# A gated recurrence in chunks of four steps: where its coefficients are summed, and into which PSUM bank

## What was changed

A chunk's first coefficients (for its step 0, 384 columns) keep bank psC0 for themselves. Those for steps 1 (256 columns) and 2 (128) lie side by side in psC1 and are summed by one matmul of 384 columns in slot 0. The matmul for step 0 of the next chunk is issued in slot 2, behind that slot's blocks, and not in slot 3. The one in slot 1 is gone. The semaphore counts follow.

```diff
--- before.py
+++ after.py
@@ -430,7 +430,7 @@
     kept_by_dve = lambda k: k - kept_by_act(k)
     levels = [*range(1, 12), 12, "12 near", *range(13, NCH)]
     level_no = lambda n, a=None: levels.index("12 near" if (n == 12 and a == 1) else n) + 1
-    pieces_before = lambda j, i: 3 * j + i
+    first_made, rest_made = (lambda j: 2 * j + 1), (lambda j: 2 * j + 2)
     used_before = lambda t: 3 * (t // CH) + min(t % CH, 3)
     t_items = lambda n: -(-nblocks(SETS[n][-1]) // 4)
     t_before = lambda n: sum(t_items(m) for m in range(1, n))
@@ -454,7 +454,8 @@
 
         n = CH - 1 - i
         a = 2 * NB * 2 * (0, 3, 5)[i]
-        return PK[:, j % 2, a:a + 2 * NB * 2 * n], psC[i % 2][:, 0:2 * NB * 2 * n]
+        at = 2 * NB * 2 * (0, 0, 2)[i]
+        return PK[:, j % 2, a:a + 2 * NB * 2 * n], psC[min(i, 1)][:, at:at + 2 * NB * 2 * n]
 
     def decayed(n):
 
@@ -487,7 +488,7 @@
                     at = lambda k: slice(CH * k, CH * k + (n - 1) * (CH + 1) + 1, CH + 1)
                     link(pool.tensor_tensor(flat[:, :, at(l), :], flat[:, :, at(l - 1), :], a_[:, :, l:CH, :], ALU.mult))
                 if j >= 2:
-                    pool.wait_ge(coef, pieces_before(j - 1, 0))
+                    pool.wait_ge(coef, rest_made(j - 2))
                 for i in range(CH - 1):
                     n = CH - 1 - i
                     out = piece(j, i)[0].rearrange("p (m b k t) -> p m k t b", m=2, k=2, t=n)
@@ -580,11 +581,11 @@
 
         @block.tensor
         def _(pe):
-            def coefficients(j, i):
-
-                src, dst = piece(j, i)
+            def coefficients(j, half):
+
                 pe.wait_ge(terms, j + 1)
-                pe.matmul(dst, ones[:, :], src, start=True, stop=True).then_inc(coef, 1)
+                pe.matmul(psC[half][:, 0:3 * P], ones[:, :], PK[:, j % 2, half * 3 * P:(half + 1) * 3 * P],
+                          start=True, stop=True).then_inc(coef, 1)
 
             released = []
 
@@ -722,15 +723,12 @@
                     coefficients(j, 1)
                     if j:
                         turn_own(j - 1)
-                if i == 1:
-                    pe.wait_ge(updated, used_before(t))
-                    coefficients(j, 2)
                 if t in at_slot:
                     make_blocks(at_slot[t])
+                if i == 2 and j + 1 < NCH:
+                    pe.wait_ge(updated, used_before(CH * j + 1))
+                    coefficients(j + 1, 0)
                 if i == 3:
-                    if j + 1 < NCH:
-                        pe.wait_ge(updated, used_before(t))
-                        coefficients(j + 1, 0)
                     prefix(j + 1)
                     if j + 1 < NCH:
                         boundary(j + 1)
@@ -839,7 +837,7 @@
             for t in range(NS):
                 j, i = divmod(t, CH)
                 n = CH - 1 - i
-                bank = psC[i % 2]
+                bank = psC[min(i, 1)]
                 A_, B_ = bank[:, 6 * 64:7 * 64], bank[:, 7 * 64:8 * 64]
                 u = U[:, :, cols(t)]
                 in_tiles = lambda x: x.rearrange("p m (c s) -> p m c s", s=4)
@@ -849,18 +847,19 @@
                 dve.tensor_tensor(in_tiles(u), X[:, :, :, K_, :, t],
                                   in_tiles(SUR.unsqueeze(1).broadcast_to((P, 2, NB))), ALU.mult).then_inc(u_ready, 1)
                 if n:
-                    dve.wait_ge(coef, pieces_before(j, i) + 1)
+                    dve.wait_ge(coef, rest_made(j) if i else first_made(j))
                     dve.wait_ge(u_ready, t + 1)
-                    c = bank[:, 0:64 * 2 * n].rearrange("p (m b k t) -> p m b k t", m=2, k=2, t=n)
+                    flat = piece(j, i)[1]
+                    c = flat.rearrange("p (m b k t) -> p m b k t", m=2, k=2, t=n)
                     link(dve.tensor_tensor(A_.rearrange("p (m b) -> p m b", m=2), c[:, :, :, Q_, 0], u, ALU.mult))
                     square(dve.tensor_tensor(nxt[:, :].rearrange("p (r s) -> p r s", s=4), x_of[:, :, Q_, :, t + 1],
                                              A_.rearrange("p (r s) -> p r s", s=4), ALU.subtract))
-                    d = bank[:, 0:64 * 2 * n].rearrange("p (r s k t) -> p r s k t", s=4, k=2, t=n)
+                    d = flat.rearrange("p (r s k t) -> p r s k t", s=4, k=2, t=n)
                     if n == 1:
                         link(dve.tensor_tensor(c[:, :, :, K_, 0], c[:, :, :, K_, 0], u, ALU.mult))
                         y, d = x_of[:, :, K_, :, t + 1], d[:, :, :, K_, 0]
                     else:
-                        whole = bank[:, 0:64 * 2 * n].rearrange("p (m b x) -> p m b x", m=2, b=NB)
+                        whole = flat.rearrange("p (m b x) -> p m b x", m=2, b=NB)
                         link(dve.tensor_tensor(whole, whole, u.unsqueeze(3).broadcast_to((P, 2, NB, 2 * n)), ALU.mult))
                         y = x_of[:, :, Q_, :, t + 2:t + 1 + n]
                         mark(dve.tensor_tensor(y, y, d[:, :, :, Q_, 1:], ALU.subtract))
```

## The computation

```python
def step(carry, inp):
    fH, sH, nS = carry
    k_t, v_t, q_t, af_t, as_t, imp_t, pw_t, nu_t = inp
    pred = (einsum('bq,bqv->bv', q_t, fH) + einsum('bq,bqv->bv', q_t, sH)) * 0.5
    err = sum((v_t - pred) ** 2, axis=-1, keepdims=True)
    surprise = sigmoid(err / (SURPRISE_TEMP + 1e-06))
    ...
    fH = af * fH + (1 - af) * surprise * (k v - k (k fH))
    sH = a_s * sH + (1 - a_s) * upd_slow * surprise * (k v - k (k sH))
    ...
```

## Where the time went without the edit

| | before |
|---|---|
| time, median of 3 | 1315.32 us |
| profiled execution | 1313.44 us, span 1311.7 us |
| busy: PE, DVE, ACT, POOL | 1097.7, 793.1, 571.8, 616.1 us |
| recurrence, first to last error matmul | 122.5 to 406.0 us |
| L587 coefficient matmuls, min / median / max | 379 / 595 / 1007 ns, 96 in all (two to a piece) |
| L718 error matmuls, median | 402 ns, 128 in all |
| PE idle, waiting for the squares (L819), at the error matmuls | 127.2 us, 78 times (with its weight loads) |
| coefficient banks: PE idle, waiting for the updates (L868) | 11.6 us, 37 times |

### Profiler output for the unedited kernel

How to read it: one execution, slowest core, us unless ns; L and a number is a source line. 1 busy time by engine, 2 the same in 40 slices (tenths; PEclk the granted TensorE clock), 3 DMA queues, 4 the chain that set the end, 5 groups by cost and what they waited for, 6 DMA issues and landing times. The chain is left out here.

```text
span 1311.7 us, 30683 instructions
## 1 busy us (share of the span) xinstructions
PE 1097.7 (84%) x11152; PEld 821.4 (63%) x11152; DVE 793.1 (60%) x1782; ACT 571.8 (44%) x1693; POOL 616.1 (47%) x819
## 2 busy tenths in 40 slices
PE   5993787888885639999999999999727999999993
PEld 3451565666663336666666666666626888888883
DVE  1377565455436567777877778777755444454445
ACT  1441111111100118888888888888721222222222
POOL 2233966656414417777787777777476000000000
PEclk8986575756655859999999999999858999999997
DMA  3000000000002033000000000000630000000001
GB/s 96 0 0 1 1 2 2 3 2 2 2 2 68 1 90 72 23 18 16 24 16 19 21 16 24 16 18 8 65 32 1 1 1 1 0 0 0 1 1 64
DMA packets 58062, 24.04 MB, mean 18 GB/s; under 512 B 39168, under 2 KB 57920, under 8 KB 57984
## 3 DMA queue, kind: packets, MB, share of 16 engines
q1 hardware_dynamic: 57984, 22.96, 7.9%
HBM read 16.66 MB, written 2.10 MB: 14 GB/s over the span
## 5 line engine op out<-in xcount | busy, mean ns | idle before, releaser
L1376 POOL TENSOR_TENSOR E<-E,RI 128x512 f32<-128x512 f32 x256 | 263.6, 1040 | 100.2 <-DVE RI L1441 99.7
L1295 PE MATMUL psU<-AT,Z 128*64 128x256 f32 x1024 | 138.6, 391 | 6.9 <-DVE x L1437 6.2
L1946 DVE TENSOR_TENSOR up_early<-up_early,e 128x512 f32<-128x512 f32 (+1 forms) x68 | 46.7, 687 | 155.6 <-PE e L1860 147.5
L1913 ACT ACTIVATE up_early<-e 128x512 f32<-128x512 f32 (+1 forms) x68 | 40.6, 598 | 214.7 <-PE e L1860 214.7
L1468 POOL MEMSET ln3eps<- 128x1 f32 x1 | 0.1, 98 | 276.8 <-POOLq L1836 276.8
L1306 DVE COPY AT<-psA 128x512 f32<-128x512 f32 x128 | 88.5, 692 | 59.5 <-PE psA L1282 57.2
L1876 PE MATMUL e<-down_parts,HH 128*128 128x256 f32 (+1 forms) x544 | 108.9, 283 | 0.7 <-DVE HL L1925 0.7
L1860 PE MATMUL e<-XTH,UH 128*128 128x512 f32 (+1 forms) x256 | 101.2, 395 | 1.7 <-PEq L1615 1.6
L1860 PE MATMUL e<-XTH,UL 128*128 128x512 f32 (+1 forms) x256 | 100.3, 392 | 0.0
L1860 PE MATMUL e<-XTL,UH 128*128 128x512 f32 (+1 forms) x256 | 99.7, 389 | 0.0
L1282 PEld LDWEIGHTS psA<-ident,E 64*128 64x128 f32 x2048 | 73.5, 138 | 32.9 <-issue 22.7
(11 more groups left out here) (336 smaller groups left out, 3304.1 us busy)
## 6 DMA issues: line engine op xcount, KB each, us to landing
x_tok<-in_x_dram SPq DMA_DIRECT2D x2, 2048.0 KB, 8.4
XX<-x SPq DMA_DIRECT2D x64, 64.0 KB, 2.0
CC<-in_ctx_dram SPq DMA_DIRECT2D x64, 64.0 KB, 2.1
up_late<-in_L_ffn_w_up_dram SPq DMA_DIRECT2D x6, 512.0 KB, 8.4
down<-in_L_ffn_w_down_dram SPq DMA_DIRECT2D x1, 2048.0 KB, 8.9
out_dram<-x SPq DMA_DIRECT2D x4, 512.0 KB, 4.2
up_early<-in_L_ffn_w_up_dram SPq DMA_DIRECT2D x2, 512.0 KB, 10.7
nm_w<-in_L_attn_nm_w_dram SPq DMA_DIRECT2D x2, 128.0 KB, 5.0
```

Of the source, the lines that this page charges most:

```text
L1295: mm = pe.matmul(rows(psU, d)[:, :], Z[:, qa % 2, jb, h * HD:(h + 1) * HD], AT[:, (a + d) % RA, jb, :], start=ha == 0 and jb == 0, stop=ha ...
L1376: pool.tensor_tensor(E[:, k % RE, :, :], E[:, k % RE, :, :], RI[:, k % RE, :].unsqueeze(2).broadcast_to((P, 2, NKEY)), ALU.mult).then_inc( ...
L1913: act.activation(SG[0:rows(c), c % 2, :], bk[2 * (c % 2)][P - rows(c):P, :], ACT.Silu).then_inc(sg_ok, 1)
L1946: dve.tensor_tensor(h, SG[0:rows(c), c % 2, :], bk[2 * (c % 2) + (c < NC)][0:rows(c), :], ALU.mult)\
```

## Forecast, written ahead of the run

No engine full; a three-engine chain over 64 slots bounds the recurrence. Eight even chunks at about 0.4 us, seven odd at 0.9, two high-clock 0.4 more each, less 1 to 3: 8 us less, 1308 us, range 1302 to 1314.

## Timing with the edit

The kernel now needs 1.6% less time.

The kernel after took 1297.06 us, the median of 4 runs (1293.64 to 1301.04), against 1315.64 us for the kernel before in the same comparison (4 runs, 1312.19 to 1322.34). The medians differ by 18.6 us, 1.4%; the ratio is 0.9844, with a 95% interval of 0.9819 to 0.9870.

The account below looks back on a forecast made before the run.

Parts of the forecast that it names:

- how much of slot 1's gain VectorE would take away: Slot 1: VectorE's update and block copy become the limit in short sets, leaving 0.5 us there, 0.9 in long ones.
- slot 3 in odd chunks: Slot 3, odd chunks: about 0.6 us gained, as the VectorE subtraction awaited is not preceded by another.
- the first chunk: Chunk 0: 1 to 3 us lost, as chunk 1's terms may come late and hold up an error matmul.
- the clock: Recurrence: no term for a changed clock; only two chunks with a high clock in slot 0 counted 0.4 us more each.
- Slot 0: Slot 0: the longer matmul costs about 0.4 us at the low clock, nothing where the clock is high.
- Slot 1: Slot 1: without wait and 128-column matmul blocks start about 1.0 us sooner; 0.5 counted in short sets, 0.9 in long.
- Slot 2: Slot 2: 1.65 us of matmul hidden in 1.96 us idle, except four chunks with blocks, where slot 3 gives them back.
- Slot 3 in even chunks: Slot 3, even chunks: 0.3 us gained, as own reads wait for a VectorE subtraction despite 1.65 us less TensorE work.
- the forecast's way to a slower kernel: Slot 2, several chunks: late GpSimd terms plus slot 0's cost outweigh slot 1, ending at 1320 us; slower given 0.07.
- The sum: Whole kernel: even chunks about 0.4 us, odd 0.9, two high-clock chunks 0.4 more each, less chunk 0's 1 to 3: 8 us.
- The stages behind are untouched: Stages after the recurrence: claimed untouched by the change, with no term in the sum.

## Review

### Why the forecast had the right sign and less than half the size

The main cause of the 18.6 us: two coefficient matmuls that stood on the chain through TensorE no longer do. Measured from error matmul to error matmul, slot 1 fell from 59.9 to 46.3 us over 16 chunks (the matmul of 128 columns and its wait), and slot 3 from 136.9 to 122.5 us (the matmul of 384 columns, about 11 us of it, and a higher clock); slots 0 and 2 gave 5.2 and 5.8 us back. In this first pair of profiles the recurrence got 17.0 us shorter, the rest of the layer 4.7 us longer, and the executions differ by 12.4 us; in a second pair these are 24.7, 5.2 and 19.6 us. The 18.6 us of the medians lie between. Single changes confirm each. With a wait and an unread matmul of 128 columns put back into slot 1 of the kernel after, it took 1306.84 us (its ratio to before 0.9917 against 0.9844), and slot 1 grew by 10.1 us. With the two pieces merged into one matmul in slot 0, but the first coefficients of the next chunk left in slot 3, it took 0.9895 of the time before, and slot 3 stood at 136.7 us.

Four steps of the forecast failed, all to the same side: how much of slot 1's gain VectorE would take away (about 10 us forecast for slots 1 and 2 together, 14.0 measured), slot 3 in odd chunks (4.2 and about 7.2), the first chunk (1 to 3 us lost, 1.0 gained) and the clock, which stood in the sum at nothing (3 to 8 us). The odd chunks of the forecast are the second, the fourth and so on here; their slot 1 took 4.1 to 4.7 us before (the long chunks), that of the even ones 3.3 to 3.6 (the short ones). Point by point:

- Slot 0, forecast 0.4 us lost per chunk at the low clock, none at the high one: right. The sum over the chunks was +5.2 us, 0.42 or 0.43 in ten of them. The trace before has three later chunks with the high clock in slot 0 (2.35 to 2.37 us), where the sum counts two, and one of them ran low in the first profile after the change (2.35 to 3.03 us).
- Slot 1, forecast 1.0 us sooner blocks, of which 0.5 us is kept in short chunks and 0.9 in long ones, as VectorE's copy would then be the limit: the gain is real, but this step failed in its limit. A short chunk went from 3.31 to 2.35 us and its next slot only from 2.31 to 2.52; a long one from 4.07 to 3.11. So a long chunk kept the whole 1.0 us and a short one 0.75: with the merge alone slot 1 lost 15.9 us and slot 2 grew by 1.9, 14.0 us for both, where the forecast counted 10.
- Slot 2, forecast the 384 columns hidden in TensorE's idle 1.96 us, save in the four chunks with blocks: right where it was hidden (2.59 to 2.53 us); it cost 0.8 us in three of the four; the other chunk lost 1.8 us, at the low clock, and got 1.5 back in slot 3.
- Slot 3 in even chunks, forecast 0.3 us: right (6.68 to 6.42 us), as the own reads, the first reads of slot 3, wait for VectorE.
- Slot 3 in odd chunks, forecast 0.6 us: this step failed, the term was too small. It is given without a row. At the low clock, in the tenth chunk, the own reads began 1.94 us after the error matmul before and 0.77 us after it now, 1.17 us sooner; at the high clock 0.83 us sooner in the fourth (1.06 and 0.23) and 0.52 in the sixth (1.30 and 0.78). The second chunk gained 1.9. By the prices below the seven odd chunks gained 7.2 us, where 0.6 each makes 4.2.
- The first chunk, forecast 1 to 3 us lost to late terms from GpSimd: this failed too. TensorE did wait 1.57 us for GpSimd in slot 2, but before it had idled 1.87 us there for VectorE's square. The slot grew by 0.9 us (by 0.2 in the second profile, where the matmul ran at the high clock), slots 1 and 3 gave 0.9 and 1.0 back, and the chunk was 1.0 us faster. It was the only chunk in which a coefficient matmul had to wait for GpSimd, so the forecast's way to a slower kernel, such waits in several chunks, did not arise.
- The sum: for an odd chunk the terms as stated make 0.6 + 0.9 - 0.4 = 1.1 us, and the sum counts 0.9. It may have set the chunks with blocks in slot 2 lower, but doesn't say so; with 1.1 the forecast would have been 9.7 us less. In even chunks it counts 0.3 us where the ends that it quotes, 236.29 and 236.69, are 0.4 apart.
- The clock, which the forecast held fixed, failed too: the granted clock of the recurrence rose from 0.61 to 0.67 and 0.68. In the long chunks the reads run at either of two levels. In the twelfth chunk the same transposes took 1.1 us each in place of 1.9, and the clock gave about 3 us. That is so in three of the four profiles with the matmul moved and in none of the four without; with the merge alone this slot was 1.6 us shorter in all. If slot 3 is priced at equal clocks (six even chunks at 0.27 us, two odd ones at 1.17, two at 0.78, two more at 0.5 and 0.9, the first two chunks at 1.0 and 1.9, and one at 1.5 that only comes back from slot 2), 11.3 us come from the matmul alone. The profiles show 14.3 us and, between the second pair, 19.5. So the clock gives 3 to 8 us of the recurrence's gain, an estimate from these rows.

Was the higher clock bought by filling TensorE's idle slot 2? An unread matmul put there in the kernel before did raise the clock to 0.64 and made it 0.6% faster (0.9909 to 0.9964). But with those columns left out of the kernel after, in all chunks where they filled idle time, it took 0.9819 of the time before, no longer than the kernel after with them (0.9844 and 0.9828), and its recurrence took 265.3 us against 283.3 and 286.3 before. So the filling is not what the change lives on. As the rest of the layer was 5.7 us shorter in that profile than in those of after, up to about 4 us in the recurrence may still be the filling's (265.3 us against 266.3 and 261.6). What keeps the clock high in the long chunks was not isolated and stays open.

A part of the gain was lost again behind the recurrence. The rest of the layer took 910.6 us in both profiles of after, from the last error matmul to the end, against 905.9 and 905.4 us in those of before, and 903.5 to 906.4 in those of the four other kernels that were run. The 30 us in which the expert stage starts, before and then after:

```profile
975.78:1005.78 30.00, 15.82 (x69) 13.05 (x70) 19.52 (x36) 4.12 (x6) 15.36 (x20) 0.70 0.00 1
```

```profile
958.65:988.65 30.00, 13.93 (x43) 10.95 (x44) 18.28 (x32) 2.58 (x4) 15.21 (x19) 0.53 0.00 1
```

TensorE was granted 0.53 of its clock there in place of 0.70 and got through 43 matmuls in place of 69; the second profile of after shows 0.54 and 44, that of before 0.71 and 73. With 16 columns in slot 2 in place of 384 that stretch had 0.72, and the rest took 904.9 us. Nothing in that stage was changed, and why its clock fell stays open. "The stages behind are untouched" was true of the code and not of the time.

### What to carry to other kernels

Look between the moment when an operand of the critical matmul is ready and the moment when the matmul starts: whatever the same engine does in between, and any wait that it sits in, can be moved to a place where it idles, and the trace gives the price of both places. Price each such matmul at the clock of its own chunk and count the whole of it, and take a limit by another engine off only where a row shows that engine ending later. On a stage whose clock swings, profile both kernels twice: the sums of the short slots repeated within 1.5 us here, those with the long reads only within 3 us.

### What the runs showed of the hardware

An unread matmul of 384 columns in idle time made a kernel faster: 1309.60 us against 1319.09 us, with the granted clock of the stage up from 0.61 to 0.64. The Trainium skill, "TensorE: Matmul & The Clock Gate", section "What's actually happening", says that the gate follows how busy TensorE has been. By that rule filling idle time helps, and this run agrees; the kernel after with 16 columns in place of 384 (clock 0.65, ratio 0.9819) shows that the time of the whole need not follow.

VectorE's square of 32 columns, 0.19 us as a rule, took 1.17 us in the kernel after where a long GpSimd instruction was under way, and ended when that one did. Timeline of all engines of the kernel after:

```profile
224.64 2.34 POOL L506 TENSOR_TENSOR W<-W,DD 128x1024 f32<-128x1024 f32 x1
...
225.87 1.17 DVE L817 TENSOR_TENSOR sqr<-perr 128x32 f32<-128x32 f32 x1
...
227.09 0.41 PE L719 MATMUL psE<-sqr,ones 128*128 128x32 f32 x2 [2.71 <-DVE sqr L817]
```

GpSimd ends at 226.98 and the square at 227.04. The square has two inputs in SBUF; the operation ahead of it, which reads one of its inputs from PSUM (L855), took its usual 0.26 us while GpSimd was busy. The Trainium skill, "SBUF — State Buffer", section "Who interferes with whom", says that a VectorE instruction with two SBUF inputs contends with a GpSimd instruction that reads SBUF, and calls the shared port pair "an exclusive lock". The trace agrees: in all eight profiles every square over 0.6 us ended within 0.06 us of a GpSimd instruction that was under way. All 64 squares together took 16.9 and 19.8 us before and 19.1 and 17.3 after, so this moved single slots by up to 2 us, in the profiles of both kernels, and is no part of the change's gain. One such square of 2.10 us lies in the first profile of after and makes slot 1 of the third chunk 4.27 us in place of 2.57 in the second, most of what sets their slot 1 sums apart (46.3 and 44.8 us).
